# Rows of scale factors spread through memory by two transfers instead of transposes, and the last two groups of layer 2 moved up one tile

## The chip, the cores and the metric

One Trainium2 chip, one core. Times are device microseconds (us) from the run of the whole program; the profile is of one execution of it. TensorE multiplies matrices into PSUM, VectorE and ScalarE work on SBUF and PSUM, GpSimd on SBUF, and SyncE (SP) issues the transfers.

## The reference

Four layers on a batch of four images of 64 x 64 pixels with 128 channels: a gated convolution with attention (layer 0), self-attention between positions (layers 1 and 3) and a gated pair layer with a layer norm (layer 2). The change touches layers 1 and 3 only:

```
xs = x.reshape(B, C, h, R, w, R).transpose(0, 1, 3, 5, 2, 4).reshape(B, C*R*R, h, w)
q = xs.reshape(B, C*R*R, h*w)
energy = einsum('bci,bcj->bij', q, q)
d = sqrt(diagonal(energy))
attn = softmax(energy / (d[:, :, None] * d[:, None, :]), axis=-1)
out = gamma * einsum('bcj,bij->bci', q, attn) + xs
```

For each position i the sum over j is divided by the sum of its exponentials and multiplied by gamma: one factor per position, the same for all channels.

## The kernel before, in words

Layer 0 takes the first part of the span. Behind it come eight **passes**, y = 0 to 7 (`LAYERS`): layer 1 or layer 3 of one image each. A pass has 32 **tiles** t, so the program's tile is n = 32 y + t (`PER` = 32, `NT` = 256): 16 blocks of 128 positions j against the first half of the positions i (1024 columns), then the same 16 against the second half. The two halves are `h = 2 y + i`. Channels lie on partitions.

For each tile n the engines do this, each in a loop that is written by hand:
- TensorE: `energy(n)`, matmuls of `xn_planes` into a pair of PSUM banks (left out where a mirrored block exists: those tiles are light), and two tiles later `apply(n - 2)`, 12 matmuls of 512 columns (`pg<-`, lines L551 to L553) that add up the output in four PSUM banks.
- ScalarE: the exponential into `pexp` (L1069, L1070), then a rounded copy `Ph` (L1076), which waits for `apply(n - 2)`.
- VectorE: the remainder `pexp - Ph` (L1534, "the split"), which `apply(n)` waits for.

Between these, lists in `turns_first(n)` and `turns_last(n)` place everything else. "qt" transposes positions of the next pass (`positions` on TensorE, `positions_low` on VectorE, L1250); "rd" spreads the inverse norms by transposes (L558), and VectorE multiplies them in (`normalise`, L1260, then a low part, L1268); "z" does the scaling; "ra", "rb", "pt", "lg" and "oo" are layer 2. Layer 2 of an image runs inside the pass that follows its layer 1 (`hosted`: y = 1, 2, 5, 6), in eight groups that start at the tiles of `L2_START`; `OUT_STEP` has the tiles of their outputs. In those passes VectorE also makes sums over rows at tiles 0 and 2 (`sum_rows`, L1300), which TensorE's "ra" (L791) takes at tile 5.

All items that need PSUM share two pairs of banks in turn, in the order of the list `ORDER`. Before an item writes its pair, `pair_free` on TensorE waits until the item two places earlier has been read by its consumer.

The scaling, "z", twice in each pass: the sums of exponentials of a half are complete after tile 26 (first half) or 31 (second half). VectorE turns them into eight columns `gz` of 128 factors (`scale_factors`, at tile 27, or at tile 0 of the next pass). TensorE spreads these by eight transposes of a broadcast column (L558, `psum<-ident,gz`) into a pair of PSUM banks, a row of 1024 factors on every partition. VectorE multiplies the four parts of `stash` by it (L1289) and adds two of them to the image `xt` (L1293); GpSimd adds the other two (`add_rows`, L1652). It stands at tile 28 (`turns_first`) and at tile 2 (`turns_last`).

SP's queue holds, pass by pass, the small transfers that mirror blocks (`mirror`, in tiles 3 to 16) and the loads and stores of images.

Of the kernel before, what the change touches and what calls it, by code (L numbers as in the profile page):

```python
# [5 lines left out]
F32 = mybir.dt.float32  # L6
# [202 lines left out]


QUARTERS = [(0, 1), (2,), (3,)]
L2_START = [6, 8, 10, 12, 14, 17, 20, 23]
QT_STEP = [22, 28, 30]
OUT_STEP = [9, 11, 13, 15, 17, 20, 23, 26, 27]


def halves_of(i):
# [4 lines left out]
def turns_first(n):  # L222

    y, t = divmod(n, PER)
    items = []
    if 1 <= y < NL:
        items += [("rd", y, 1)] if t == 0 else [("qt", y, 3)] if t == 2 else [("rd", y, 2)] if t == 4 else []
    if y + 1 < NL:
        items += [("rd", y + 1, 0)] if t == 30 else []
    if y < NL and t == 28:  # L230
        items.append(("z", y, 0))
    if y < NL and hosted(y) is not None:
        items += [("ra", hosted(y), 0)] if t == 5 else []
        if t - 1 in L2_START:
            items.append(("lg", hosted(y), L2_START.index(t - 1)))
        if t in L2_START:
            items.append(("pt", hosted(y), L2_START.index(t)))
    return items


def turns_last(n):

    y, t = divmod(n, PER)
    items = []
    if y >= 1 and t == 2:
        items.append(("z", y - 1, 1))
    if y < NL and hosted(y) is not None:
        items += [("rb", hosted(y), 0)] if t == 5 else []
        if t in OUT_STEP:
            items.append(("oo", hosted(y), OUT_STEP.index(t)))  # L250
    if y + 1 < NL and t in QT_STEP:
        items.append(("qt", y + 1, QT_STEP.index(t)))
    return items


def pair_slots():
# [12 lines left out]
def build_program(nc, x, W1, b1, W2, b2, Wq, bq, Wk, bk, Wv, bv, W3, b3, gamma1,  # L269
                  Wleft, bleft, Wright, bright, Wgate, bgate, Weq, beq, Wout, bout, ln_scale, ln_bias, gamma3, out):  # L270
    y0 = nc.dram_tensor("after_layer0", (B, H, W, C), F32, kind="Internal").ap()
    ctx = ExitStack()
    with ctx:  # L273
        def keep(name, shape, dt=F32):
# [86 lines left out]
        Pl = pg[:, 2 * IHALF:4 * IHALF].rearrange("p (a n) -> p a n", a=2)  # L361
        slots = kept[:, :, :].rearrange("p (i t) n -> p i t n", t=TILES)

        def staged(y, k):

            return stash if k == 3 or (y, k) == (0, 0) else slots[:, (4, 2, 1, None, 4)[k]]
# [10 lines left out]
        w1_loaded, w2_loaded = sem("w1_loaded"), sem("w2_loaded")  # L377
        pool_set, dve_set, act_set = sem("pool_set"), sem("dve_set"), sem("act_set")
        out_sent = sem("out_sent")
        mirror_sent = [sem(f"mirror_sent{i}") for i in range(len(TURNED))]  # L380
        xt_loaded = [sem(f"xt_loaded{i}") for i in range(2)]
        names_a = """pads x_transposed elu_min elu_exp elu_read xeh_ready xe_ready c1_mm c1h_ready c1_ready
# [38 lines left out]
        def _(sp):  # L421
# [76 lines left out]
            def mirror(y, k):  # L498
# [14 lines left out]
                for u in range(4):  # L513
                    for a in range(4):
                        src = staged(y, k)[a * SQ:(a + 1) * SQ].rearrange("p t (k n) -> p (t k) n", n=P)[:, :, u * SQ:(u + 1) * SQ]
                        dst = to[u * SQ:(u + 1) * SQ].rearrange("p t (k n) -> p (t k) n", n=P)[:, :, a * SQ:(a + 1) * SQ]
                        sp.dma_start(dst, src).then_inc(mirror_sent[k], 16)

            def send(y, groups):
                b = batch(y)  # L520
                ob = out[b].rearrange("c (g h r) k -> g r c h k", r=R, h=8)
                for g in groups:
                    sp.wait_ge(S["x_pool"], 4 * y + g + 1)
                    sp.wait_ge(S["x_dve"], 4 * y + g + 1)
                    for r1 in range(R):
                        src = XTb[b % 2][r1:P:R, g * 8 * C:(g + 1) * 8 * C].rearrange("p (h k) -> p h k", k=C)
                        sp.dma_start(ob[g, r1], src).then_inc(out_sent, 16)

            sent = 0
            for y in range(NL + 1):  # L530
                if y >= 1 and LAYERS[y - 1][0] == 3:
                    send(y - 1, range(2, 4))
                    sent += 1
                    if batch(y - 1) + 2 < B:
                        sp.wait_ge(out_sent, OUT_SENT * sent)
                        load_batch(batch(y - 1) + 2)
                if y < NL:
                    for k in range(len(TURNED)):
                        mirror(y, k)
                    if LAYERS[y][0] == 3:  # L540
                        send(y, range(2))
            sp.wait_ge(out_sent, OUT_SENT * B)
# [654 lines left out]
        def _(dve):  # L1197
# [80 lines left out]
                dve.wait_ge(S["gz_step"], n + 2)  # L1278
                ts(gz_, gz_, bias[:, gcol:gcol + 1], None, ALU.mult).then_inc(S["gz_step"], 1)

            def scale_half(y, i, pair):
                h = 2 * y + i
                dve.wait_ge(S["stash_act"], 2 * h + 2)
                dve.wait_ge(S["stash_dve"], 2 * h + 2)
                for q in range(2):
                    dve.wait_ge(S["zrow_mm"], 2 * h + q + 1)
                    for r2 in range(R):
                        t = stash[:, 2 * r2 + q]
                        tt(t, t, psum[:, pair + q, :], ALU.mult).then_inc(S["scaled_ready"], 1)  # L1289
                for q in range(2):  # L1290
                    dve.wait_ge(S["scaled_ready"], 4 * h + 2 * q + 2)
                    xv = xtv(batch(y))[:, 1, (2 * i + q) * CHUNK:(2 * i + q + 1) * CHUNK]
# [81 lines left out]
            def turn(item):  # L1374
# [5 lines left out]
                elif kind == "rd":  # L1380
                    normalise(y, i, pair)
                elif kind == "z":
                    scale_half(y, i, pair)
                elif kind == "ra":
                    dve.wait_ge(S["ra_mm"], y + 1)
                    nc.vector.tensor_copy(rsum[:], psum[:, pair, 0:H]).then_inc(S["rs_ready"], 1)
# [132 lines left out]
            for n in range(NT + 3):  # L1519
# [17 lines left out]
                    pixels_out(NG - 1)  # L1537
                for item in turns_last(n):
                    turn(item)
                if t in (0, 2) and y < NL and hosted(y) is not None:  # L1540
                    sum_rows(y - 1, t // 2)

# [2 lines left out]
        def _(gp):  # L1545
# [131 lines left out]
            for n in range(NT + 3):  # L1677
# [9 lines left out]
                for kind, k, i in turns_first(n) + turns_last(n):  # L1687
                    if kind == "rd":
                        normalised_low(k, i)
                    elif kind == "z":  # L1690
                        add_rows(k, i)


POOL_IDENT = 2
# [41 lines left out]
```

## Time and profile before

| What | Value |
|---|---|
| median of 3 runs | 2571.63 us (2569.55 to 2580.17) |
| the profiled execution, its own time | 2580.86 us |
| its span, first to last instruction | 2579.1 us |
| TensorE busy | 2500.2 us (97%) |
| VectorE busy | 1469.6 us (57%) |
| ScalarE busy | 1238.9 us (48%) |
| GpSimd busy | 475.6 us (18%) |
| mean granted TensorE clock | 0.988 |

In the rows further down, a row of a timeline has the start in us, the busy time in us, the engine, the line, the operation, output and inputs, their shapes and the number of instructions merged into the row. A bracket at its end says how long the engine sat idle before and what ended that. The busy time of a matmul is modelled, and successive matmuls overlap, so the distance of two starts tells what one costs.

### The profile page before, as it was taken

To read this page: it belongs to the slowest core of one execution; us is meant where nothing else is said; L and a number is where in the kernel's file an instruction comes from. 1 tells how busy PE (TensorE), PEld (TensorE's weight loads), DVE (VectorE), ACT (ScalarE), POOL (GpSimd) and SP (SyncE) were. 2 spreads that over 40 slices of the span, in tenths; PEclk is the share of its full clock that TensorE was granted. 3 is DMA by queue.
4 is the path that set the end of the run, shared out by engine and by line. 5 is a ranking of instruction groups with operands and counts; after the bars stand their busy time and mean duration, and the time that the engine had idled before them with its cause. 6 is when DMAs were issued, how large, how long until landed. Compare 5 with 4: busy or idle time off the path is not lost. (4 is left out here: it accounts for less than half of the span.)

```text
span 2579.1 us, 34525 instructions
## 1 busy us (share of the span) xinstructions
PE 2500.2 (97%) x12772; PEld 1797.3 (70%) x12776; DVE 1469.6 (57%) x2291; ACT 1238.9 (48%) x2166; POOL 475.6 (18%) x463
## 2 busy tenths in 40 slices
PE   8999999999999999987999999999999999999998
PEld 6765556655566556643688878878888888787886
DVE  3355534556255643556546678676464567867744
ACT  3233443344333443335456465565564646646554
POOL 3110101010111001000001254252020214415401
PEclk9999999999999999988899999999999999999999
DMA  3000000000000000110140310403406022031151
GB/s 98 21 25 14 25 13 25 25 25 13 25 25 25 9 17 17 51 40 5 29 66 1 58 25 7 65 13 82 66 28 112 10 40 43 1 55 28 41 75 33
DMA packets 428934, 88.76 MB, mean 34 GB/s; under 512 B 343008, under 2 KB 428768, under 8 KB 428768
## 3 DMA queue, kind: packets, MB, share of 16 engines
q1 hardware_dynamic: 428768, 86.55, 17.3%
q8 instruction: 104, 1.70, 0.3%
q14 instruction: 62, 0.51, 0.1%
HBM read 27.78 MB, written 16.78 MB: 17 GB/s over the span
## 5 line engine op out<-in xcount | busy, mean ns | idle before, releaser
L1534 DVE TENSOR_TENSOR pg<-pexp,pg 128x1024 fp32r<-128x1024 f32 x256 | 339.1, 1324 | 374.5 <-ACT pg L1076 373.0
L1244 DVE TENSOR_REDUCE mpart<-psum 128x2 f32<-128x1024 f32 (+1 forms) x288 | 335.8, 1166 | 371.3 <-PE psum L658 294.7
L1021 ACT ACTIVATE prob<-psum 128x1024 f32<-128x1024 f32 (+1 forms) x288 | 282.2, 982 | 442.2 <-PE psum L690 308.7
L551 PE MATMUL psum<-pg,t_planes 128*128 128x512 f32 x1024 | 416.7, 407 | 3.5 <-DVE pg L1534 3.4
L1076 ACT ACTIVATE pg<-pexp 128x1024 fp32r<-128x1024 f32 x256 | 271.5, 1060 | 296.0 <-PE psum L553 294.9
L553 PE MATMUL psum<-pg,t_planes 128*128 128x512 f32 x1024 | 405.1, 396 | 0.0
L552 PE MATMUL psum<-pg,t_planes 128*128 128x512 f32 x1024 | 404.7, 395 | 0.0
L551 PE MATMUL psum<-planes,w2h 128*128 128x512 f32 x576 | 261.5, 454 | 0.0
L551 PE MATMUL psum<-xn_planes 128*128 128x512 f32 (+3 forms) x640 | 236.3, 369 | 0.6
L552 PE MATMUL psum<-xn_planes 128*128 128x512 f32 (+3 forms) x640 | 232.8, 364 | 0.0
L553 PE MATMUL psum<-xn_planes 128*128 128x512 f32 (+3 forms) x640 | 232.2, 363 | 0.0
L553 PE MATMUL psum<-planes,w2l 128*128 128x512 f32 x576 | 231.4, 402 | 0.0
L552 PE MATMUL psum<-planes,w2h 128*128 128x512 f32 x576 | 231.3, 402 | 0.0
L551 PEld LDWEIGHTS psum<-pg,t_planes 128*128 128x128 f32 x1024 | 192.7, 188 | 48.7 <-issue 8.3
L553 PEld LDWEIGHTS psum<-pg,t_planes 128*128 128x128 f32 x1024 | 192.3, 188 | 46.3
L552 PEld LDWEIGHTS psum<-pg,t_planes 128*128 128x128 f32 x1024 | 192.9, 188 | 39.2
L1070 ACT ACTIVATE pexp<-psum 128x1024 f32<-128x1024 f32 (+1 forms) x192 | 148.5, 773 | 120.2 <-PE psum L553 120.1
L551 PEld LDWEIGHTS psum<-planes,w2h 128*128 128x128 f32 x576 | 108.8, 189 | 94.3 <-issue 80.7
L658 PE MATMUL psum<-kop,qop 32*128 32x512 f32 (+1 forms) x576 | 142.6, 490 | 29.4 <-DVE mpart L1244 20.1
L716 PE MATMUL psum<-prob,vaug 128*32 128x512 f32 (+1 forms) x1152 | 162.4, 615 | 0.0
L658 PEld LDWEIGHTS psum<-kop,qop 32*128 32x128 f32 x576 | 54.6, 184 | 145.2 <-DVE mpart L1244 73.9
L690 PE MATMUL psum<-qop,kop 32*128 32x512 f32 (+1 forms) x576 | 143.2, 496 | 5.4 <-ACT prob L1021 4.5
(231 smaller groups left out, 4206.7 us busy)
## 6 DMA issues: line engine op xcount, KB each, us to landing
kept<-kept SPq DMA_DIRECT2D x496, 64.0 KB, 2.3
kept<-stash SPq DMA_DIRECT2D x144, 64.0 KB, 2.3
xin<-in_x SPq DMA_DIRECT2D x32, 256.0 KB, 3.2
obuf<-in_x SPq DMA_DIRECT2D x32, 256.0 KB, 2.8
after_layer<-obuf SPq DMA_DIRECT2D x32, 256.0 KB, 2.4
xt_a<-after_layer SPq DMA_DIRECT2D x4, 1024.0 KB, 7.4
xt_b<-after_layer SPq DMA_DIRECT2D x4, 1024.0 KB, 9.2
out_x<-xt_a SPq DMA_DIRECT2D x16, 256.0 KB, 2.6
```

Of the source, the lines that this page charges most:

```text
L551: mm(o, wh, xh, start=start, stop=False)
L552: mm(o, wh, xl, start=False, stop=False)
L553: return mm(o, wl, xh, start=False, stop=stop)
L658: last = mm(psum[:, bank + a, 0:width], qop[rows_, g % 3, t * P:(t + 1) * P], kop[rows_, kslot(key), 0:width], start=True, stop=True)
L690: last = mm(psum[:, exp_bank(g, i) + a, w0:], kop[rows_, kslot(key), (t0 + a) * P:(t0 + a + 1) * P], qop[rows_, g % 3, w0:], start=True, s ...
L716: last = mm(psum[q * G32:(q + 1) * G32, bP, w0:], vaug[:, (key % VSLOTS) * TILES + q, :], prob[:, (e + q // 2) % 4, q % 2, w0:], start=n = ...
L1021: a(prob[:, e % 4, :, w0:], psum[:, exp_bank(g, i):exp_bank(g, i) + 2, w0:], ACT.Exp).then_inc(S["exp_done"], 1)
L1070: a(pexp[:, n % 2, c1:], both[:, c1:], ACT.Exp, accum_out=zsum[:, ih, j:j + 1]).then_inc(S["p_ready"], 1)
L1076: a(Ph[:, n % 2], pexp[:, n % 2], ACT.Copy).then_inc(S["ph_ready"], 1)
L1244: red(mpart[:, 2 * tp:2 * tp + 2, kc], psum[:, bank:bank + 2, 0:width], AX.X, ALU.max).then_inc(S["s_drained"], 1)
L1534: tt(Pl[:, n % 2], pexp[:, n % 2], Ph[:, n % 2].bitcast(F32), ALU.subtract).then_inc(S["pl_ready"], 1)
```

## The change

For 15 of the 16 halves the row of factors no longer comes from TensorE. SP writes `gz` into memory, waits until that has landed, and loads the row from there into every partition, into a part of SBUF that is free at that time (`factor_row`, 1024 columns of slot 1 of `kept`). VectorE multiplies by the row in SBUF. The last half of all, `h = 15`, keeps its transposes. The scaling of the first half moves from the head of tile 28 to the end of tile 29 on VectorE and GpSimd; that of the second half stays at the end of tile 2. "z" leaves `ORDER` with the transposes. Groups 6 and 7 of layer 2 begin one tile earlier, and three of their outputs come one tile earlier.

```
-L2_START = [6, 8, 10, 12, 14, 17, 20, 23]
+L2_START = [6, 8, 10, 12, 14, 17, 19, 22]
 QT_STEP = [22, 28, 30]
-OUT_STEP = [9, 11, 13, 15, 17, 20, 23, 26, 27]
+OUT_STEP = [9, 11, 13, 15, 17, 20, 22, 25, 26]
...
-    if y < NL and t == 28:
-        items.append(("z", y, 0))
...
-    if y >= 1 and t == 2:
+    if y == NL and t == 2:
         items.append(("z", y - 1, 1))
...
+def scaled_at(n):
+    y, t = divmod(n, PER)
+    return [(y, 0)] if t == 29 and y < NL else [(y - 1, 1)] if t == 2 and 1 <= y < NL else []
...
+    factors = nc.dram_tensor("factors", (2 * NL, KT // 2 * P), F32, kind="Internal").ap()
...
+        factor_row = slots[:, 1].rearrange("p t n -> p (t n)")[:, 0:KT // 2 * P]
...
+            def spread_factors(y, i):
+                h = 2 * y + i
+                sp.wait_ge(S["gz_step"], 3 * h + 3)
+                sp.dma_start(factors[h].rearrange("(k p) -> p k", p=P), gz[:, 8 * i:8 * i + 8], allow_slow_non_contiguous=True).then_inc(factors_out, 16)
+                sp.wait_ge(factors_out, 16 * (h + 1))
+                if h >= 1:
+                    sp.wait_ge(S["scaled_ready"], 4 * h)
+                sp.dma_start(factor_row, bcast(factors[h], P, KT // 2 * P)).then_inc(factors_in, 16)
...
             for y in range(NL + 1):
+                if 1 <= y < NL:
+                    spread_factors(y - 1, 1)
...
                     for k in range(len(TURNED)):
                         mirror(y, k)
+                    spread_factors(y, 0)
...
-            def scale_half(y, i, pair):
+            def scale_half(y, i, row):
...
+                if h < 2 * NL - 1:
+                    dve.wait_ge(factors_in, 16 * (h + 1))
+                else:
+                    dve.wait_ge(S["zrow_mm"], 2)
                 for q in range(2):
-                    dve.wait_ge(S["zrow_mm"], 2 * h + q + 1)
                     for r2 in range(R):
                         t = stash[:, 2 * r2 + q]
-                        tt(t, t, psum[:, pair + q, :], ALU.mult).then_inc(S["scaled_ready"], 1)
+                        tt(t, t, row[:, q * CHUNK:(q + 1) * CHUNK], ALU.mult).then_inc(S["scaled_ready"], 1)
...
+                for k, i in scaled_at(n):
+                    scale_half(k, i, factor_row)
+                    add_half(k, i)
                 if t in (0, 2) and y < NL and hosted(y) is not None:
                     sum_rows(y - 1, t // 2)
...
+                for k, i in scaled_at(n):
+                    add_rows(k, i)
```

VectorE at the end of pass y = 0, from `scale_factors` at tile 27 on, before (`pg` is the split of a tile, `stash` the scaling, `xn` the normalising):

```order
L1275 TENSOR_REDUCE gz<-zsum 128x8
L1277 RECIPROCAL gz<-gz 128x8
L1279 TENSOR_SCALAR gz<-gz,bias 128x8
L1534 TENSOR_TENSOR pg<-pexp,pg 128x1024
L1289 TENSOR_TENSOR stash<-stash,psum 128x512 x4
L1293 TENSOR_TENSOR xt_a<-stash,xt_a 128x512 x2
L1534 TENSOR_TENSOR pg<-pexp,pg 128x1024
L1250 TENSOR_TENSOR t_planes<-psum,t_planes 128x512 x2
L1534 TENSOR_TENSOR pg<-pexp,pg 128x1024
L1260 TENSOR_TENSOR xn<-xt_b,psum 128x512 x4
L1268 TENSOR_TENSOR xn_planes<-xn,xn_planes 128x512 x2
L1534 TENSOR_TENSOR pg<-pexp,pg 128x1024
```

The same place in the changed kernel, whose line numbers are some 24 to 30 higher:

```order
L1299 TENSOR_REDUCE gz<-zsum 128x8
L1301 RECIPROCAL gz<-gz 128x8
L1303 TENSOR_SCALAR gz<-gz,bias 128x8
L1564 TENSOR_TENSOR pg<-pexp,pg 128x1024 x2
L1274 TENSOR_TENSOR t_planes<-psum,t_planes 128x512 x2
L1564 TENSOR_TENSOR pg<-pexp,pg 128x1024
L1316 TENSOR_TENSOR stash<-stash,kept 128x512 x4
L1323 TENSOR_TENSOR xt_a<-stash,xt_a 128x512 x2
L1284 TENSOR_TENSOR xn<-xt_b,psum 128x512 x4
L1292 TENSOR_TENSOR xn_planes<-xn,xn_planes 128x512 x2
L1564 TENSOR_TENSOR pg<-pexp,pg 128x1024
```

The scaling and its additions have moved behind the split of tile 29 and now stand between it and the normalising products of tile 30; the splits of tiles 27 and 28 have nothing between them.

SP's transfers of passes 0 and 1, before (each row of `kept` is a run of mirror transfers):

```order
L517 DMA kept<-stash 32x16x32 x16
L517 DMA kept<-kept 32x16x32 x32
L517 DMA kept<-stash 32x16x32 x16
L517 DMA kept<-kept 32x16x32 x64
L517 DMA kept<-stash 32x16x32 x16
```

And in the changed kernel:

```order
L527 DMA kept<-kept 32x16x32 x32
L527 DMA kept<-stash 32x16x32 x16
L527 DMA kept<-kept 32x16x32 x16
L533 DMA factors<-gz 128x8x1
L538 DMA kept<-factors 128x1024
L533 DMA factors<-gz 128x8x1
L538 DMA kept<-factors 128x1024
L527 DMA kept<-kept 32x16x32 x48
```

Four transfers for the two halves of pass 0 stand between the mirrors of pass 0 and those of pass 1.

## Rows read from the trace of the kernel before

**Rows 1.** Page, part 1: busy us, share of the span, instructions

```profile
PE   2500.2 (97%) x12772; PEld 1797.3 (70%) x12776; DVE 1469.6 (57%) x2291; ACT 1238.9 (48%) x2166; POOL 475.6 (18%) x463
```

**Rows 2.** Timeline of TensorE, pass y = 0, tiles 28, 31 and 0

```profile
1377.04 1.03 PE L558 MATMUL psum<-ident,gz 128*128 128x128 f32 x8
1377.83 0.48 PE L551 MATMUL psum<-pg,t_planes 128*128 128x512 f32 x1
...
1392.05 0.60 PE L861 MATMUL psum<-ident,kept 128*128 128x128 f32 x4
...
1396.26 0.40 PE L551 MATMUL psum<-xn_planes 128*128 128x512 f32 x1
```

**Rows 3.** Timeline of VectorE, pass y = 0, tiles 28 to 30

```profile
1377.78 2.48 DVE L1289 TENSOR_TENSOR stash<-stash,psum 128x512 f32<-128x512 f32 x4
1380.17 2.46 DVE L1293 TENSOR_TENSOR xt_a<-stash,xt_a 128x512 f32<-128x512 f32 x2
1382.56 1.21 DVE L1534 TENSOR_TENSOR pg<-pexp,pg 128x1024 fp32r<-128x1024 f32 x1
...
1387.41 1.22 DVE L1534 TENSOR_TENSOR pg<-pexp,pg 128x1024 fp32r<-128x1024 f32 x1 [2.15 <-ACT pg L1076]
1388.55 2.47 DVE L1260 TENSOR_TENSOR xn<-xt_b,psum 128x512 f32<-128x512 f32 x4
1390.94 2.58 DVE L1268 TENSOR_TENSOR xn_planes<-xn,xn_planes 128x512 fp32r<-128x512 f32 x2
1393.44 1.21 DVE L1534 TENSOR_TENSOR pg<-pexp,pg 128x1024 fp32r<-128x1024 f32 x1
1394.58 1.28 DVE L1250 TENSOR_TENSOR t_planes<-psum,t_planes 128x512 fp32r<-128x512 f32 x2
```

**Rows 4.** Timeline of TensorE, pass y = 1, tiles 26 to 0

```profile
1542.98 0.47 PE L551 MATMUL psum<-pg,t_planes 128*128 128x512 f32 x1 [0.85 <-DVE pg L1534]
...
1559.92 0.66 PE L861 MATMUL psum<-ident,kept 128*128 128x128 f32 x4 [0.71 <-DVE stash L1289]
...
1566.14 0.66 PE L861 MATMUL psum<-ident,kept 128*128 128x128 f32 x4 [1.59 <-DVE t_planes L1250]
...
1576.39 0.39 PE L551 MATMUL psum<-xn_planes 128*128 128x512 f32 x1
```

**Rows 5.** Timeline of TensorE, pass y = 1, tiles 2 to 5

```profile
1413.64 1.03 PE L558 MATMUL psum<-ident,gz 128*128 128x128 f32 x8
1414.71 0.33 PE L551 MATMUL psum<-xn_planes 128*128 128x128 f32 x1
...
1428.69 1.00 PE L791 MATMUL psum<-rowpair,xpart 128*128 128x64 f32 x8
```

**Rows 6.** Timeline of VectorE, pass y = 1, tiles 27 and 29

```profile
1551.19 0.41 DVE L1279 TENSOR_SCALAR gz<-gz,bias 128x8 f32<-128x8 f32 x1
...
1566.01 1.21 DVE L1534 TENSOR_TENSOR pg<-pexp,pg 128x1024 fp32r<-128x1024 f32 x1
```

**Rows 7.** Two lines of VectorE: durations in ns (min/median/max), first and last start

```profile
L1289 DVE TENSOR_TENSOR stash<-stash,psum x64: 646/678/689, 1377.8 to 2571.8; 128x512 f32<-128x512 f32 x64
...
L1293 DVE TENSOR_TENSOR xt_a<-stash,xt_a x16: 677/1308/1860, 1380.2 to 2441.1; 128x512 f32<-128x512 f32 x16
```

**Rows 8.** Timeline of GpSimd, pass y = 0, tile 28

```profile
1378.90 2.58 POOL L1652 TENSOR_TENSOR xt_a<-stash,xt_a 128x512 f32<-128x512 f32 x2
```

**Rows 9.** Timeline of VectorE, pass y = 1, tiles 2 to 4

```profile
1416.76 2.44 DVE L1289 TENSOR_TENSOR stash<-stash,psum 128x512 f32<-128x512 f32 x4
...
1421.14 3.87 DVE L1300 TENSOR_REDUCE xpart<-xt_a 128x128 f32<-128x1024 f32 x2
...
1426.69 1.25 DVE L1260 TENSOR_TENSOR xn<-xt_b,psum 128x512 f32<-128x512 f32 x2
```

**Rows 10.** Transfers by issue: count, KB of one, median us to landing

```profile
kept<-kept SPq DMA_DIRECT2D x496, 64.0 KB, 2.3
...
obuf<-in_L_conv_W SPq DMA_DIRECT2D x1, 576.0 KB, 5.3
```

More of the change, by code:

```diff
@@ L379, in build_program @@
         out_sent = sem("out_sent")
+        factors_out, factors_in = sem("factors_out"), sem("factors_in")
         mirror_sent = [sem(f"mirror_sent{i}") for i in range(len(TURNED))]
@@ L1284, in scale_half, with add_half @@
                 dve.wait_ge(S["stash_dve"], 2 * h + 2)
+                if h < 2 * NL - 1:
+                    dve.wait_ge(factors_in, 16 * (h + 1))
+                else:
+                    dve.wait_ge(S["zrow_mm"], 2)
                 for q in range(2):
-                    dve.wait_ge(S["zrow_mm"], 2 * h + q + 1)
                     for r2 in range(R):
                         t = stash[:, 2 * r2 + q]
-                        tt(t, t, psum[:, pair + q, :], ALU.mult).then_inc(S["scaled_ready"], 1)
+                        tt(t, t, row[:, q * CHUNK:(q + 1) * CHUNK], ALU.mult).then_inc(S["scaled_ready"], 1)
+            def add_half(y, i):
+                h = 2 * y + i
                 for q in range(2):
@@ L1382, in turn @@
                 elif kind == "z":
-                    scale_half(y, i, pair)
+                    scale_half(y, i, psum[:, pair:pair + 2, :].rearrange("p a n -> p (a n)"))
                 elif kind == "ra":
@@ L1539, in _ @@
                     turn(item)
+                for kind, k, i in turns_first(n) + turns_last(n):
+                    if kind == "z":
+                        add_half(k, i)
+                for k, i in scaled_at(n):
+                    scale_half(k, i, factor_row)
+                    add_half(k, i)
                 if t in (0, 2) and y < NL and hosted(y) is not None:
```

## The prediction, made before the changed kernel ran

> **What bounds it now.** I read the page first: TensorE is busy for 97% of the span [rows 1], so time is won by taking work or waits off TensorE and lost by giving it new waits. Then I read the timelines of TensorE and VectorE at the end of a pass, where the change moves work. Ends of matmuls are modelled, so I follow starts, above all that of the first matmul of the next pass's tile 0, at 1396.26 [rows 2]. At such a place one looks not for the busier engine but for how far VectorE is ahead. It ends the four normalising products of tile 30 (L1260) when the next instruction starts, at 1390.94 [rows 3]; tile 31 begins on TensorE at 1392.05 [rows 2] and writes the PSUM pair that these products read (`pair_free` waits for the item two earlier in `ORDER`, which is "rd"). The lead is 1.1 us. The next is smaller: `positions_low` of tile 30 (L1250) ends at 1394.58 + 1.28 = 1395.86 [rows 3], and tile 0 takes that pair at 1396.26. The four passes that carry layer 2 (hosting passes: y = 1, 2, 5, 6) have no lead at all: there TensorE waits 0.85 us in the loop of tile 26, 0.71 before tile 29 and 1.59 before tile 30 [rows 4].
>
> **Transposes removed.** 15 of the 16 groups of eight go. At tile 28 the group starts at 1377.04 and the next matmul at 1377.83: 0.79 us [rows 2]. At tile 2 it is 1413.64 to 1414.71: 1.07 us [rows 5]. Together 8 x 0.79 + 7 x 1.07 = 13.8 us, but only where TensorE doesn't wait soon after.
>
> **Scaling moved from the head of tile 28 to the tail of tile 29.** Four products (L1289) and two additions (L1293) take VectorE from 1377.78 to 1382.56, 4.78 us [rows 3]. TensorE pays nothing for them there: VectorE had only just caught up with ScalarE, and its next work, the split of tile 28 (L1534), could hardly have begun earlier. At the new place they stand right in front of the normalising products of tile 30, behind the split of tile 29. That split can't come earlier than by what TensorE saves before it, since its input is ScalarE's copy, which waits for a product of TensorE. Call the length of scaling and adding S. In a pass without layer 2 (y = 0, 3, 4) VectorE then runs without a pause: split of tile 29 ends at 1387.41 + 1.22 - 0.79 = 1387.84, S, four normalising products 2.39 (1388.55 to 1390.94), two low parts L1268 2.50, split of tile 30 1.14, `positions_low` 1.28, each by the distance of starts in [rows 3]. Tile 0 starts at 1387.84 + S + 7.31 = 1395.15 + S against 1396.26: S - 1.11 late. Already at S = 4.78 TensorE would wait 3 us before tile 31, where it had a lead.
>
> In a hosting pass the split of tile 29 starts at 1566.01 and takes 1.21 [rows 6]. TensorE reaches it earlier by the transposes (0.79), by the wait before tile 29 (0.71), which was for the scaling itself, and by the wait of 0.85 (below): 1567.22 - 2.35 = 1564.87. Tile 0 starts at 1564.87 + S + 7.31 = 1572.18 + S against 1576.39 [rows 4]: S - 4.21 late. The 1.59 is in this: it is a wait that is replaced. The last pass has no next one; it only gains 0.79.
>
> **What S becomes.** The factor was read from PSUM and is now read from SBUF, so the products read two tensors of SBUF. With one operand in PSUM they take 646 to 689 ns, always; the additions, with both in SBUF, 677 to 1860 [rows 7]. GpSimd adds its half of the rows meanwhile: two additions in 2.58 us from 1378.90 [rows 8]. They overlap VectorE's additions for 1.31 us (1380.17 to 1381.48), and the pair of additions takes 2.39 where two undisturbed ones take 2 x 0.60 (0.60 is the distance of the products): 1.19 lost in 1.31 shared, nine tenths. GpSimd starts after the first product, so now nearly all of its 2.58 us lies beside VectorE instructions of that form. S = 6 x 0.60 + 0.9 x 2.58 = 5.9. Bounds: 4.78, if products aren't slowed by what slows additions, and 3.6 + 2.58 = 6.2. The Trainium skill (GPSIMD Engine Reference, Key points) says that GpSimd shares its SBUF interfaces with VectorE and contends with those VectorE instructions that have two SBUF inputs. By that rule the products are slowed as the additions are; the trace agrees for the additions and shows no such product yet. With the rule the sum below is +20.2, without it +6.3.
>
> **Scaling at tile 2** stays where it was on VectorE, and takes 4.38 today (1416.76 to 1421.14) [rows 9]; by the same sum 5.9. In hosting passes two long sums (L1300) and the normalising products of tile 4 follow. These end at 1426.69 + 1.25 = 1427.94 [rows 9], and TensorE's row sums (L791), which need their PSUM pair, start at 1428.69 [rows 5]: a lead of 0.75. Without the transposes TensorE is there at 1427.62, and the products end at 1427.94 + 1.52 = 1429.46: 0.77 later than today. The 1.07 is given back. Bounds: -0.75 (S unchanged) to +1.07 (S = 6.2). In y = 3, 4 and 7 there are no sums and VectorE is far ahead: -1.07 each.
>
> **The two transfers.** In a hosting pass the factors are ready at 1551.19 + 0.41 = 1551.6 [rows 6] and needed at 1564.87, so 13.3 us are there. The first transfer writes 1024 pieces of 4 bytes. The nearest row is a transfer of 512 pieces of 128 bytes, 2.3 us to landing [rows 10]; I take 2.3 to 4.6. The second moves 512 KB; a load of 576 KB took 5.3, a bound from above, and 2.3 is one from below. Sum 4.6 to 9.9: hidden. SP's next mirrors wait for tile 3 anyway, so nothing queues behind.
>
> **Groups 6 and 7 of layer 2 one tile earlier.** Their work is the same, so only waits count. The 0.85 us is TensorE waiting for a split (L1534) [rows 4]. With both groups earlier, GpSimd's parts of them come earlier too and no longer lie beside that split, so I count the 0.85 as gone. Against it stands that group 6's weights now follow its transposes without a tile's energies between. Bounds: 0.85 either way, four times.
>
> **Sum** against the profiled execution (2580.86 us, 2579.1 of it span). Tile 0 after y = 0, 3, 4: 3 x (5.9 - 1.11) = 14.4. After y = 1, 2, 5, 6: 4 x (5.9 - 4.21) = 6.8. Tile 2 in hosting passes: 4 x 0.77 = 3.1. Other transposes: -3 x 1.07 - 0.79 = -4.0. Total +20.2 us. With S at its lower end: 11.0 + 2.3 - 3.0 - 4.0 = +6.3; at the upper: 15.3 + 8.0 + 4.3 - 4.0 = +23.5. The median of the three runs, 2571.63, is 9 us under the profiled one; I add the change to the median: 2571.63 + 20.2 = 2591.8. A change under 0.5% (12.9 us) can't be told from none here.
>
> **Rivals.** *The products aren't slowed* (S = 4.78): +6.3, 2577.9, no change that shows. For it: products are untouched in every row so far. Against it: those had an operand in PSUM. With one S at all places the sum is 11 S - 44.7, so it decides at S = 5.2, where that passes 12.9.
> *The boundary doesn't bind*, faster: if the waits before tiles 31 and 0 didn't appear, the 13.8 us would come in full, and in hosting passes the 0.85, 0.71 and 1.59 would go: 13.8 + 4 x 3.15 = 26.4, so 2545.2. It needs VectorE to end the normalising products before 1391.26 in y = 0, 3.7 us earlier than even the short S allows. I see no room for that.
> *The factors come late*, still slower: if the two transfers take over 13.3 us, each us more is a us at the seven ends of passes; at 15 us 12 us on top, 2604. Against it: 9.9 at most by the rows. The Trainium skill speaks for it (DMA: Bandwidth & Descriptors, Rules for kernel authors): a strided last dimension lowers to one descriptor per element, and here it is the first transfer's. No run here shows such a store yet.
>
> **How the numbers follow.** Forecast 0.62, products not slowed 0.26, boundary not binding 0.06, late factors 0.06. The likeliest is 2591.8; the slower cases by themselves span 2585 to 2606. The range reaches down over the +6.3 with some 4 us for the spread of the runs, 2574, and up over +23.5 and part of the late case, 2606. Slower takes the forecast (but for 0.02 under the limit) and the late factors: 0.66; within 0.5% 0.28; faster 0.06.
>
> **What would show it.** Right: TensorE waits some 5 us before tile 31 of y = 0, 3, 4, put down to the normalising products; VectorE's products of 0.6 us stretched to 1 and more while GpSimd adds; the two reductions of `gz` (tiles 27 and 0) about 5 us further apart in those passes than today; row sums waiting at tile 5 in hosting passes. Wrong: a lead left before tile 31, products at 0.68 beside GpSimd, or VectorE waiting for a transfer ahead of the scaling.

## The result, and the profile after

The changed kernel takes 2630.22 us in the median of 4 runs (2624.08 to 2631.48), the kernel before 2573.14 beside it; the ratio is 1.0209, 95% interval 1.0191 to 1.0228. It is slower, as forecast, but by 2.1% where 0.8% was forecast, and outside the range. The profiled execution took 2629.58 us, 2627.9 of it span: 48.8 more than before, where the sum was 20.2.

The page's first part after. TensorE has 120 instructions less (15 groups of eight transposes) and nearly the same busy time as before [rows 1], some of it now at a lower clock (below); what was added besides is time in which it waits.

```profile
PE 2502.9 (95%) x12652; PEld 1799.4 (68%) x12656; DVE 1474.2 (56%) x2291; ACT 1239.4 (47%) x2166; POOL 477.5 (18%) x463
```

The end of pass y = 0 first: VectorE's timeline after, scaling (L1316), adding (L1323) and the start of the normalising products (L1284), which answers to [rows 3].

```profile
1385.73 3.60 DVE L1316 TENSOR_TENSOR stash<-stash,kept 128x512 f32<-128x512 f32 x4
1389.26 2.37 DVE L1323 TENSOR_TENSOR xt_a<-stash,xt_a 128x512 f32<-128x512 f32 x2
1391.56 2.46 DVE L1284 TENSOR_TENSOR xn<-xt_b,psum 128x512 f32<-128x512 f32 x4
```

S is 1391.56 - 1385.73 = 5.83 us, against the 5.9 of the sum. TensorE's timeline at the same place, answering to [rows 2], shows the wait before tile 31 and the first matmul of tile 0:

```profile
1394.08 0.76 PE L885 MATMUL psum<-ident,kept 128*128 128x128 f32 x4 [4.68 <-DVE xn L1284]
...
1399.92 0.39 PE L575 MATMUL psum<-xn_planes 128*128 128x512 f32 x1
```

That is the wait of some 5 us that was to be seen. But from tile 31 to tile 0 it is now 5.84 us, where the same matmuls took 4.21 before [rows 2].

A pass that carries layer 2, y = 1. VectorE's timeline after, with the factors, the split of tile 29 and the scaling (it answers to [rows 6]):

```profile
1558.03 0.23 DVE L1303 TENSOR_SCALAR gz<-gz,bias 128x8 f32<-128x8 f32 x1
...
1568.47 1.23 DVE L1564 TENSOR_TENSOR pg<-pexp,pg 128x1024 fp32r<-128x1024 f32 x1 [2.17 <-ACT pg L1100]
1571.88 3.59 DVE L1316 TENSOR_TENSOR stash<-stash,kept 128x512 f32<-128x512 f32 x4 [2.19 <-DMA kept<-factors]
```

VectorE waits 2.19 us for the second transfer. SP's queue after shows why, with the start of each transfer's issue:

```profile
1558.29 0.37 SPq L533 DMA_DIRECT2D factors<-gz  x1
1567.87 0.33 SPq L538 DMA_DIRECT2D kept<-factors  x1
```

The second is issued 9.6 us after the first, since it waits for the store to land. The list of transfers after (count, size of one, median us from issue to landing):

```profile
kept<-factors SPq DMA_DIRECT2D x15, 512.0 KB, 3.9
factors<-gz SPq DMA_DIRECT2D x15, 4.0 KB, 9.9
```

TensorE's timeline of y = 1 after (answering to [rows 4]), again tile 31 and tile 0, 6.77 us apart:

```profile
1580.21 1.11 PE L885 MATMUL psum<-ident,kept 128*128 128x128 f32 x4 [6.93 <-DVE xn L1284]
1586.98 0.39 PE L575 MATMUL psum<-xn_planes 128*128 128x512 f32 x1
```

The table of stretches over that place has the length, then the busy time of TensorE, its weight loads, VectorE, ScalarE and GpSimd, then TensorE's granted clock:

```profile
1573.00:1580.00 7.00, 0.28 (x3) 0.09 (x1) 7.00 (x9) 1.60 (x3) 3.88 (x3) 0.67 0.00 0
1580.00:1584.00 4.00, 3.79 (x16) 3.60 (x17) 4.00 (x5) 4.00 (x13) 2.06 (x2) 0.50 0.00 0
1584.00:1588.00 4.00, 4.00 (x16) 3.16 (x15) 0.98 (x2) 2.11 (x7) 1.02 (x1) 0.80 0.01 4
```

The granted clock falls to 0.50, the lower of its two levels (1.2 GHz), during the wait, and tile 31 begins at that level. All seven ends have such a stretch. At y = 0 it begins only 0.4 us behind the start of tile 31 and lasts 3.4 us; at the others it begins in the wait and lasts 6.8 us (y = 3, 4) or 10.2 us (y = 1, 2, 5, 6).

Last, tile 4. TensorE's timeline of y = 1 after has a wait there that was not forecast, and GpSimd's shows the work to which it belongs:

```profile
1426.72 0.62 PE L582 MATMUL psum<-ident,rd 128*128 128x128 f32 x4 [1.36 <-ACT pexp L1094]
```

```profile
1421.14 1.69 POOL L1688 TENSOR_TENSOR xt_a<-stash,xt_a 128x512 f32<-128x512 f32 x1 [15.10 <-DVE stash L1316]
1423.46 1.68 POOL L1688 TENSOR_TENSOR xt_a<-stash,xt_a 128x512 f32<-128x512 f32 x1 [0.63 <-DVE stash L1316]
1425.11 1.47 POOL L1660 TENSOR_TENSOR rd<-d,half 128x4 f32<-128x4 f32 x1
```

The profile names ScalarE's exponentials, but the transposes read `rd`, which GpSimd writes (L1660) until 1426.58, 0.14 before they start. Before, both additions ran in 2.58 us without a pause and `rd` was done at 1421.49, ahead of TensorE.

**A yardstick.** The first reduction of `gz` stands at tile 27, the second at tile 0 of the next pass. The distance of their starts, "the end" of a pass, holds the whole boundary; from the second to the next first is "the rest". It reads VectorE; where TensorE's place at tile 0 differs, the text says so. Each kernel's trace gives these (us):

| kernel | ends of y = 0, 3, 4 | ends of y = 1, 2, 5, 6 | rest, y = 1, 2, 5, 6 | rest, y = 3, 4, 7 |
|---|---|---|---|---|
| before | 26.23 to 26.24 | 28.16 to 28.17 | 151.97 to 152.02 | 123.85, 123.53, 122.61 |
| after | 31.87, 32.47, 32.69 | 31.91, 32.30, 32.56, 32.19 | 155.09 to 155.15 | 125.18, 124.07, 123.54 |
| tables alone | 26.23 to 26.24 | 23.15 to 23.18 | 153.76 to 153.79 | 123.57, 123.80, 122.57 |

Executions also differ by some microseconds ahead of the first pass (its first reduction starts between 1361 and 1374 in these traces), which the ends and rests leave out.

### The profile page after: what moved, and what is told of

Same layout as the page of the kernel before. It is cut to its first block, busy times and chain, and to the rows that moved or that the text cites. A ratio compares the mean times of both kernels' runs of the same rounds, so it can differ in the third digit from the quotient of the medians.

```text
span 2627.9 us, 34318 instructions
## 1 busy us (share of the span) xinstructions
PE 2502.9 (95%) x12652; PEld 1799.4 (68%) x12656; DVE 1474.2 (56%) x2291; ACT 1239.4 (47%) x2166; POOL 477.5 (18%) x463
## 4 chain that ended last, share of the span: by engine, by line
PE 78%; DVE 10%; ACT 4%; DMA 3%; issue 3%; SPq 2%; POOL 0%; DVEq 0%; ACTq 0%; POOLq 0%
PE psum L575 21%; PE psum L576 19%; PE psum L577 19%; PE psum L740 5%; PE psum L682 4%; SPq L527 2%; DMA factors<-gz 2%; DVE mpart L1268 2%; DVE stash L1316 2%; PE psum L714 1%; PE psum L640 1%; ACT prob L1045 1%; DMA kept<-factors 1%; PE psum L756 1%; ACT pg L1100 1%
## 5 line engine op out<-in xcount | busy, mean ns | idle before, releaser
L1564 DVE TENSOR_TENSOR pg<-pexp,pg 128x1024 fp32r<-128x1024 f32 x256 | 318.6, 1245 | 409.4 <-ACT pg L1100 407.8
L575 PEld LDWEIGHTS psum<-pg,t_planes 128*128 128x128 f32 x1024 | 195.5, 191 | 48.2 <-issue 4.8
L577 PEld LDWEIGHTS psum<-pg,t_planes 128*128 128x128 f32 x1024 | 194.5, 190 | 47.2
L576 PEld LDWEIGHTS psum<-pg,t_planes 128*128 128x128 f32 x1024 | 195.2, 191 | 39.8
```

What stands on the lines that cost most here:

```text
L575: mm(o, wh, xh, start=start, stop=False)
L576: mm(o, wh, xl, start=False, stop=False)
L577: return mm(o, wl, xh, start=False, stop=stop)
L1564: tt(Pl[:, n % 2], pexp[:, n % 2], Ph[:, n % 2].bitcast(F32), ALU.subtract).then_inc(S["pl_ready"], 1)
```

## The experiments

Ratios are to the kernel before on the same chip; the interval is 95%. "Theory" is mine after the result: S as forecast, a late store, half clock behind the waits, and GpSimd's inverse norm behind its additions. In the expectations "as it is" and 1.021 stand for the changed kernel.

**The tables alone.** The kernel before with the two new lists of steps:

```diff
-L2_START = [6, 8, 10, 12, 14, 17, 20, 23]
+L2_START = [6, 8, 10, 12, 14, 17, 19, 22]
-OUT_STEP = [9, 11, 13, 15, 17, 20, 23, 26, 27]
+OUT_STEP = [9, 11, 13, 15, 17, 20, 22, 25, 26]
```

> The kernel before with nothing changed but the two tables (groups 6 and 7 of layer 2 one tile earlier); transposes and scaling stay. Theory (the tables did no harm; the loss comes from the scaling and its transfers): the waits of 0.85, 0.71 and 1.59 us of hosting passes go or shrink, the new wait of 0.83 us before group 6's weights stays, so 4 x 0.8 to 4 x 2.3 us faster: 2564 to 2570, ratio 0.996 to 0.999. Rival (the moved groups cost time by themselves): slower, ratio above 1.002.

Measured: 2566.66 us, ratio 0.9949 (0.9932 to 0.9967), faster than both kernels. VectorE's timeline of y = 1 in this kernel, the two reductions of `gz`:

```profile
1550.81 0.20 DVE L1275 TENSOR_REDUCE gz<-zsum 128x8 f32<-128x32 f32 x1
...
1573.96 0.20 DVE L1275 TENSOR_REDUCE gz<-zsum 128x8 f32<-128x32 f32 x1
```

The end is 23.15 us where it was 28.17, with no wait of TensorE left in it; the rest is 1.8 longer, as the last group's output now stands ahead of tile 27. Net 3.2 per pass: not the 0.85 alone but all of 0.85 + 0.71 + 1.59 = 3.15 went. So the tables gain 13 us, and by the medians the rest of the change costs not 57 but 70 (63.4 between the two profiled executions). The changed kernel is compared with this one below.

**Group 7 alone moved** (the kernel before with `L2_START` ending 20, 22 and `OUT_STEP` 23, 25, 26).

> The kernel before with only group 7 of layer 2 and the outputs behind it one tile earlier; group 6 stays at tile 20. Theory: the wait of 0.83 us at tile 20 is group 6's and does not come; the waits at tiles 26 and 28 to 30 of hosting passes shrink as in the run with both groups: 4 x 1.6 to 4 x 3.1 us faster, ratio 0.995 to 0.9975. Rival (the waits at the end of a hosting pass are the scaling's own, not the last output's): ratio 0.999 to 1.001.

Measured: 2564.18 us, 0.9944 (0.9928 to 0.9960): the same gain. Group 6 adds nothing to it.

**Old tables in the changed kernel.**

> The changed kernel with the two tables as before: the transfers and the moved scaling alone. Theory: nearly all of the loss stays, ratio 1.018 to 1.024, since the tables change hosting passes by a us or two each. Rival (the moved groups are part of the loss): ratio 1.015 or less.

Measured: 2628.52 us, 1.0196 (1.0177 to 1.0215). With the transfers the tables make no difference that shows: the ends of y = 1, 2, 5, 6 are 1.4 to 1.9 us longer than in the changed kernel, the rests 1.7 to 1.8 shorter. VectorE's chain sets the ends there, so work moved out of them on TensorE only becomes waiting.

**A faster store.** The changed kernel; each partition writes its eight factors as one piece of 32 bytes. The factors then stand in another order, so the rows are scaled by the wrong ones.

```diff
-sp.dma_start(factors[h].rearrange("(k p) -> p k", p=P), gz[:, 8 * i:8 * i + 8], ...)
+sp.dma_start(factors[h].rearrange("(p k) -> p k", p=P), gz[:, 8 * i:8 * i + 8])
```

> The changed kernel, but the first transfer writes the 8 factors of a partition next to one another (128 pieces of 32 bytes in place of 1024 of 4): the factors reach the products in a wrong order, the work is the same. Theory (the late factors are one of four prices): the store lands in 2 to 3 us in place of 9.9, VectorE no longer waits for the load in hosting passes (2.2 to 2.8 us, four times), and TensorE's half clock there gets shorter: 10 to 15 us faster than the changed kernel, ratio 1.015 to 1.017. Rival (the slow store is the main cause): ratio 1.008 or less.

Measured: 2610.47 us, 1.0140 (1.0119 to 1.0161), a little under the ratio expected. The list of transfers of this kernel, and TensorE's wait before tile 31 of y = 1:

```profile
factors<-gz SPq DMA_DIRECT2D x15, 4.0 KB, 1.4
```

```profile
1568.45 1.11 PE L885 MATMUL psum<-ident,kept 128*128 128x128 f32 x4 [4.68 <-DVE xn L1284]
```

The store lands in 1.4 us, VectorE doesn't wait, and the ends of y = 1, 2, 5, 6 are 29.13 to 29.39: 2.8 to 3.2 shorter each, 12.0 in all. Those of y = 0, 3, 4 stay (31.83 to 32.62). The late store is 12 us of the miss: 9.5 of VectorE's waits (2.10 to 2.83 each), most of the rest a shorter stretch at half clock (6.8 us for 10.2).

The slow store's packets are not what takes the time. In the changed kernel's trace all 1024 of them run from 0.9 to 1.8 us behind the issue, and the store lands some 7 to 9 us later; here the 128 packets are mostly through by 1.0 us, and it lands 0.4 later. So the time passes between the last packet and the landing. Why it does, and whether the 4 bytes or the number of pieces brings it on, no run separates.

**One half at a time.** The changed kernel with only the second half (tile 2) by transfers, the first scaled at tile 28 from transposes:

```diff
 def scaled_at(n):
-    return [(y, 0)] if t == 29 and y < NL else [(y - 1, 1)] if t == 2 and 1 <= y < NL else []
+    return [(y - 1, 1)] if t == 2 and 1 <= y < NL else []
...
```

> The changed kernel, but the first half of each pass is scaled at tile 28 from transposes, as before; only the second half (tile 2) comes by transfers. Both tables are the new ones, so its basis is the run with the tables alone (0.995 of the kernel before). Theory: the ends of passes come back to the 26.2 and 23.2 us (between the two reductions of gz) of the tables alone, and what is left is the wait for GpSimd's inverse norm at tile 4, about 1.2 us net in each of seven passes, 8 us: ratio 0.998, and no stretch at half clock. By the prediction's terms (tile 2: 4 x 0.77 - 3 x 1.07, nothing) it stays at 0.995. Rival, the rest of the loss sits at tile 2 as well: 1.005 and over.

Measured: 2568.72 us, 0.9970 (0.9958 to 0.9982). Ends of 26.2 and 23.1 to 23.2, no half clock in them, and the rests of the changed kernel (155.12 to 155.18). As the theory had it. And the other way round, only the first half by transfers (`scaled_at` keeps `(y, 0)` at tile 29):

> The changed kernel, but the second half is scaled at tile 2 from transposes, as before; only the first half (tile 29) comes by transfers. New tables. Theory: the whole loss at the ends of passes stays (31.9 to 32.7 us between the reductions of gz, 53 us over the tables alone) and the wait at tile 4 goes: ratio 1.015 to 1.017. By the prediction's terms, without late factors and half clock, the ends of passes cost 21 us over the kernel before: 1.008.

Measured: 2629.20 us, 1.0201 (1.0185 to 1.0216), more than either expectation. The rests are those of the tables alone (153.69 to 153.80), as expected. But VectorE's timeline of y = 1 shows the factors later still:

```profile
1573.18 3.59 DVE L1315 TENSOR_TENSOR stash<-stash,kept 128x512 f32<-128x512 f32 x4 [3.74 <-DMA kept<-factors]
```

The wait is 3.74 where it was 2.19 (the load's median is 4.8 here, 3.9 before), and the ends are up to 34.0. The transfers' time scatters, and with the store on the path that scatter is paid; the stretch at half clock scatters with it (tile 31 to tile 0 takes 5.9 to 7.3 us).

**GpSimd's inverse norm first.** The changed kernel; at tile 2 GpSimd computes `rd` ahead of its additions.

```diff
-if kind == "qt" and i >= 1:
+if kind == "qt" and i >= 1 and not (i == 3 and 1 <= k < NL):
     inverse_norm(k, i - 1)
 ...
+for kind, k, i in turns_first(n):
+    if kind == "qt" and i == 3:
+        inverse_norm(k, 2)
 for k, i in scaled_at(n):
     add_rows(k, i)
```

> The changed kernel with one thing moved: GpSimd computes its inverse norm for tile 4 (y = 1 to 7) ahead of its additions at tile 2, not behind them. Theory: TensorE's wait of 1.4 us before the transposes of tile 4, and its like in seven passes, was for that inverse norm, which the additions had delayed; it goes, and 8 to 14 us come back: ratio 1.015 to 1.018. Rival: the wait is for ScalarE's exponentials, to which the profile puts it down, or the additions, now later, delay something as long: 1.021 as it is.

Measured: 2625.41 us, 1.0194 (1.0178 to 1.0211): 0.0015 lower than the changed kernel, with overlapping intervals, so half a miss. TensorE's timeline of y = 1 in this kernel:

```profile
1419.90 0.60 PE L582 MATMUL psum<-ident,rd 128*128 128x128 f32 x4
...
1427.80 1.10 PE L815 MATMUL psum<-rowpair,xpart 128*128 128x64 f32 x8 [1.78 <-DVE xn L1284]
```

The wait at tile 4 is gone, so it was GpSimd's and not ScalarE's. In y = 3, 4, 7 the rests fall to 123.48, 122.52 and 121.91, 4.9 less together. In the passes with layer 2 they stay (155.18 to 155.26), since the row sums now wait instead, 1.78 us: this is the wait that the prediction put there (from 1427.62 to 1429.46, 1.84). One had covered the other. The ends are 3.7 us longer in all than in the changed kernel, as VectorE waits longer for its factors (3.1 to 3.5 us in the passes with layer 2), so little of the 4.9 is left in the run's time.

**The operand alone.** The kernel before, everything in its place; only the scaling products read `xn` in SBUF, other numbers of the same size, so the rows are scaled by something else than the factors.

```diff
-tt(t, t, psum[:, pair + q, :], ALU.mult)
+tt(t, t, xn[:, q, :], ALU.mult)
```

> The kernel before, all of it in its place, transposes too; only the products that scale read their second operand from SBUF (other numbers of the same size, so the rows are scaled by something else than the factors). Theory: the products stretch beside GpSimd as in the changed kernel and S goes from 4.8 to about 5.9; the ends of passes have cover for it in y = 0, 3, 4 and hardly any in y = 1, 2, 5, 6, and tile 2 and GpSimd's inverse norm come later: +5 to +15 us, ratio 1.002 to 1.006. Rival, the form of the operand costs nothing: 1.000, S at 4.8.

Measured: 2601.52 us, 1.0097 (1.0082 to 1.0113), more than expected. VectorE's timeline of y = 0 in this kernel:

```profile
1377.27 3.71 DVE L1289 TENSOR_TENSOR stash<-stash,xn 128x512 f32<-128x512 f32 x4
1380.90 2.40 DVE L1293 TENSOR_TENSOR xt_a<-stash,xt_a 128x512 f32<-128x512 f32 x2
1383.22 1.21 DVE L1534 TENSOR_TENSOR pg<-pexp,pg 128x1024 fp32r<-128x1024 f32 x1
```

S is 5.95, from the form of the operand alone, and costs 0.2 there (end 26.42). Of the time, 12.5 us go in the ends of the passes with layer 2, now 29.67 to 33.15, and 7.7 in the rests. GpSimd's timeline of y = 1 shows how such an end grows:

```profile
1559.13 5.15 POOL L1669 TENSOR_TENSOR xt_a<-xt_a,rstd 128x512 f32<-128x512 f32 x1
1564.37 1.28 POOL L1671 TENSOR_TENSOR xt_a<-xt_a,ln_b 128x512 f32<-128x512 f32 x1
1565.60 2.55 POOL L1652 TENSOR_TENSOR xt_b<-stash,xt_b 128x512 f32<-128x512 f32 x2
1568.11 2.62 POOL L1624 TENSOR_TENSOR rd<-d,half 128x8 f32<-128x8 f32 x1
```

Here VectorE's four products ran undisturbed in 2.49 us, and GpSimd's own product beside them took 5.15 instead of 1.04; its inverse norm came 3.2 us later against the first reduction of the pass, and TensorE waited 3.79 for it. So does it at y = 2 and 5. At y = 6 the products are slowed instead: S is 7.73, and TensorE waits 2.64 us for them. So the contention is paid by either engine.

The same wait of 3.8 us at y = 5, 2 and 1 is followed by no stretch at half clock, by one of 3.4 us and by one of 6.8, and these ends are 30.37, 31.93 and 33.15: here half clock costs 1.6 and 2.8 us.

**The place alone.** The kernel before; transposes and scaling of the first half stand at tile 29, factors from PSUM as before.

> The kernel before with one thing moved: the first half's transposes and its scaling stand at tile 29, not at tile 28 (factors from PSUM as before, old tables, no transfers). Theory: S stays at 4.8, and the place alone costs: in y = 0, 3, 4 the boundary comes S - 1.1 + 0.8 = 3.7 to 4.5 us later, in y = 1, 2, 5, 6 1.4 to 2.2, together 17 to 22, and the half clock behind the new waits some 7 more: ratio 1.008 to 1.011. Without half clock 1.006 to 1.0085. Rival, VectorE has room behind tile 29 and the place costs nothing: 1.000.

Measured: 2588.23 us, 1.0044 (1.0029 to 1.0059), under both forecasts and over the rival's 1.000. VectorE's timeline of y = 0 in this kernel:

```profile
1379.41 2.47 DVE L1289 TENSOR_TENSOR stash<-stash,psum 128x512 f32<-128x512 f32 x4
1381.80 2.05 DVE L1293 TENSOR_TENSOR xt_a<-stash,xt_a 128x512 f32<-128x512 f32 x2
1383.77 2.47 DVE L1260 TENSOR_TENSOR xn<-xt_b,psum 128x512 f32<-128x512 f32 x4
```

S is 4.36 (the additions stretch less than at tile 28), and the end of y = 0 is 29.46: 3.22 longer, where S - 1.11 is 3.25. I had added 0.8 for the transposes, which stand behind what the split waits for. TensorE waits 2.62 us at each of the seven ends, and six of them see no half clock; the table of stretches has it at y = 3 only, whose end is 30.54, 1.08 longer than at y = 0:

```profile
1896.00:1900.00 4.00, 3.60 (x14) 3.22 (x15) 4.00 (x6) 1.06 (x2) 1.51 (x2) 0.57 0.24 72
```

**Store and inverse norm mended together.**

> The changed kernel with two mends at once: the store of the factors in 128 pieces of 32 bytes (the factors then stand in another order, so the rows are scaled by the wrong ones of them), and GpSimd's inverse norm for tile 4 ahead of its additions. Theory: no wait for a transfer is left, the wait at tile 4 is gone in y = 3, 4, 7 and turns into the predicted wait of the row sums (1.8 us) in the others: the prediction's terms plus half clock, ratio 1.011 to 1.013. Rival: the two losses hid one another and the ratio stays at the 1.014 of the store alone.

Measured: 2608.18 us, 1.0120 (1.0099 to 1.0140), at the middle of what was expected; the rival's 1.014 is at the interval's edge, but the trace decides for the two being separate: the ends of y = 1, 2, 5, 6 are 29.05 to 29.11 and the rests of y = 3, 4, 7 123.23, 122.76 and 121.59.

**GpSimd's additions later.** The changed kernel; at the end of a pass GpSimd adds behind its low part of tile 30, when VectorE has scaled.

```diff
-for k, i in scaled_at(n):
+for k, i in (scaled_at(n) if n % PER == 2 else scaled_at(n - 1) if n % PER == 30 else []):
     add_rows(k, i)
```

> The changed kernel; GpSimd adds the rows of the first half not beside VectorE's products at tile 29 but behind its own low part of tile 30. Theory: with GpSimd quiet S falls from 5.8 to 6 x 0.6 = 3.6, so the seven ends of passes are 2.2 us shorter each, and a little less of them runs at half clock: 15 to 20 us less than the changed kernel, ratio 1.013 to 1.015. Rivals: products with both operands in SBUF are slow by themselves (S near 5.8 and 1.021 as it is); or the additions, now beside the split of tile 30, delay that as much, 1.018 and over.

Measured: 2623.56 us, 1.0176 (1.0158 to 1.0195): less gained than expected. VectorE's timeline of y = 1 in this kernel:

```profile
1562.21 2.50 DVE L1316 TENSOR_TENSOR stash<-stash,kept 128x512 f32<-128x512 f32 x4 [3.71 <-DMA kept<-factors]
1564.62 1.29 DVE L1323 TENSOR_TENSOR xt_b<-stash,xt_b 128x512 f32<-128x512 f32 x2
1565.83 2.47 DVE L1284 TENSOR_TENSOR xn<-xt_a,psum 128x512 f32<-128x512 f32 x4
```

S is 3.62, as the theory had it, so products with both operands in SBUF are as fast as any when GpSimd is quiet. In y = 1, 1.5 of the 2.2 us gained went again, since the factors came that much later. The second rival shows as well: beside the additions, now behind the scaling, the split of tile 30 takes 2.31 to 2.34 us at all seven ends, 1.21 in the changed kernel, so another 1.1 of the gain went there.

**All three mended.**

> The changed kernel with all three mends: store in pieces of 32 bytes (factors in another order, so the rows are scaled by the wrong ones), GpSimd's inverse norm first at tile 2, its additions of the first half behind its low part of tile 30. Theory: what is left over the tables alone is S - 1.1 = 2.5 us at seven ends of passes, 1.4 at tile 2 of four, less half clock since the waits are short: ratio 1.004 to 1.008, still slower than the kernel before. Rival: without its three misses the change gains, 0.995 and less.

Measured: 2596.68 us, 1.0072 (1.0055 to 1.0089): within what was expected, and still slower than before. TensorE's timeline of y = 3 in this kernel:

```profile
1912.67 0.66 PE L885 MATMUL psum<-ident,kept 128*128 128x128 f32 x4 [2.48 <-DVE xn L1284]
1918.59 0.50 PE L575 MATMUL psum<-xn_planes 128*128 128x512 f32 x1 [1.49 <-DVE t_planes L1274]
```

At y = 2, 3, 4 the clock holds; the same wait of 2.48 at y = 0, 1, 5, 6 is followed by half clock. Two stretches of the same length behind that wait, y = 1 and y = 2:

```profile
1576.00:1580.00 4.00, 3.30 (x15) 3.21 (x16) 4.00 (x5) 4.00 (x11) 4.00 (x3) 0.61 0.00 0
1759.00:1763.00 4.00, 3.60 (x23) 3.20 (x24) 4.00 (x4) 4.00 (x12) 4.00 (x4) 1.00 0.02 4
```

The ends differ by 0.9 us (3.34 to 3.40 over the tables alone with half clock, 2.43 to 2.47 without), but TensorE doesn't: counted from the first reduction, its first matmul of tile 0 starts at 27.21 us at y = 0 and at 27.22 at y = 3, and by tile 1 the two kinds of end are equally late. The half clock costs nothing there, because where the clock holds TensorE waits another 1.5 us for VectorE before tile 0.

That wait is GpSimd's doing again. Tile 0 is 3.4 to 3.5 us late at all seven ends, where S - 1.11 with S = 3.62 is 2.51, since the moved additions lie beside the split of tile 30. GpSimd's timeline and VectorE's at y = 3:

```profile
1914.49 4.00 POOL L1688 TENSOR_TENSOR xt_b<-stash,xt_b 128x512 f32<-128x512 f32 x2
```

```profile
1915.01 2.33 DVE L1564 TENSOR_TENSOR pg<-pexp,pg 128x1024 fp32r<-128x1024 f32 x1
```

The split takes 1.1 us more than the 1.21 of [rows 3], and `positions_low`, for which TensorE waits, stands behind it. So half of what a quiet GpSimd gave to S was lost one step later: the contention was moved, not mended.

## Why the prediction was wrong, step by step

Against the tables alone the prediction's terms and the spans of the profiled executions (2627.9 - 2564.5 = 63.4) compare so. The tables' 3.15 per pass was part of the prediction's 4.21, which leaves 1.06:

| place | predicted | measured |
|---|---|---|
| ends of y = 0, 3, 4 | 3 x (5.9 - 1.11) = 14.4 | 5.63 + 6.24 + 6.46 = 18.3 |
| ends of y = 1, 2, 5, 6 | 4 x (5.9 - 1.06) = 19.4 | 8.76 + 9.13 + 9.39 + 9.01 = 36.3 |
| the seven rests | 4 x 0.77 - 3 x 1.07 = -0.1 | 8.2 |
| last pass from tile 27 to the end | -0.8 | +0.8 |
| ahead of the first pass | 0 | -0.2 |
| sum | 32.9 | 63.4 |

- **What bounds it, and the scaling moved**: right. With the place alone, where the clock holds, the first matmul of tile 0 is 3.14 us later at y = 0, and S - 1.11 is 3.25. In the changed kernel VectorE's chain is right too: counted from the first reduction of `gz` (at 1370.54 after, 1372.51 before), it ends `positions_low` of tile 30 at 28.31 us, and 1395.15 + S is 28.47. What came on top at y = 0 is TensorE's own (the clock, below). With all mended the chain is 1.1 us longer than the formula's, by the split of tile 30.
- **What S becomes**: right in size, 5.83 for 5.9, and the rival of undisturbed products falls. The loss isn't spread, though: at y = 0 one of the four products and one of the two additions take 1.8 us, one for each of GpSimd's additions (1.7), and the other four take 0.68. The operand alone gives 5.95, a quiet GpSimd 3.62. The Trainium skill (GPSIMD Engine Reference, Key points) has the two engines contend for SBUF where VectorE reads two inputs from it; the trace agrees, 5.83 us beside GpSimd's additions and 3.62 without them.
- **The two transfers**: this step failed, "Sum 4.6 to 9.9: hidden". The store alone took 9.9 where I took 2.3 to 4.6, and store and load together 13.6 (1558.26 to 1571.88). The time for them was not 13.3 but 11.4 (1558.26 to 1569.69): I let tile 29 come earlier by the tables, but not that they move the last group's output to before the factors. Worth 12.0 us by the run with the faster store. In y = 0, 3, 4 the same transfers were just in time, so a late one costs four ends and not the seven that the rival counted. I had bounded 1024 pieces of 4 bytes by the time of 512 pieces of 128, a row of half the count, and gave late factors a chance of 0.06. The Trainium skill (DMA: Bandwidth & Descriptors, Rules for kernel authors) has one descriptor per element for a strided last dimension, which I cited and then underweighted; the trace agrees on the count (1024 packets of 4 bytes for one store).
- **A term that was missing: the clock.** I priced the waits, not what follows them. With the fast store the ends of y = 1, 2, 5, 6 are still 4.9 us above the terms and the ends of y = 0, 3, 4 are 3.9, together some 9; every one of them has a stretch at half clock. It is TensorE that is late there: with the fast store it takes 5.84 to 6.62 us from tile 31 to tile 0, where it took 4.21 before, and starts tile 0 without a wait, 1.1 to 1.9 us after VectorE has ended `positions_low`. In the trace before, TensorE's longest waits there are of 1.6 us [rows 4], and the granted clock stays at 1.00.
- **Scaling at tile 2**: the formula was right, the place wrong. I followed VectorE to the row sums but not GpSimd, whose additions wait for VectorE's products and whose inverse norm stands behind them. It binds first, at tile 4. Measured 8.2 for -0.1; in it is a wait at the change of halves (1.08 us at y = 3, 0.44 at y = 7) that no term had and whose cause stays open. With the inverse norm first the predicted wait of the row sums appears (1.78 for 1.84), and behind it, as in the changed kernel, one more of 0.56 for the copy of the sums (L820 waits for L1416), which no term had.
- **Transposes removed**: the instructions went, their time didn't come back where TensorE waits. In the last pass the 0.79 was counted as gained; there the scaling stands ahead of the split of tile 30, TensorE waits 1.40 us for that split, and the last end and the tail cost 0.8.
- **Groups 6 and 7**: the 0.85 was rightly counted as gone. The tables alone gain 13 us, but at ends that VectorE sets that is no gain.

The three gaps, 12.0 (store), about 9 (clock) and 8.3 (the rests, most of it tile 4), with 1.6 at the tail make 30.9 of the missing 30.5. That the forecast was right about "slower" is the place and S; nearly half of the 63.4 us came by terms that it lacked or had far too small. Mending the first and third, and moving the contention, left the kernel at 1.0072, and the place of the scaling alone loses 11 us, so no form tried here gains on the kernel with the tables alone, 0.995.

Left open: why the clock falls behind waits of 2.5 to 3.8 us at some ends and not at others, and what holds up the landing of the slow store.

## What to carry to other kernels

A transfer that replaces an engine's work is hidden only if its time to landing fits the time from the value's birth to its use, both read from the order after the change. A row of other pieces is no bound for that time: 512 pieces of 128 bytes within SBUF took 2.3 us, 1024 of 4 bytes to memory 9.9. Where a step makes one engine later, follow every engine that shares its semaphores, the quiet one too: here GpSimd's next instruction bound first. A new wait of TensorE of several microseconds can cost more than its length, so look at the granted clock behind it, and at whether another engine would have kept TensorE waiting anyway.

## What the runs showed of the hardware

- The same 4 KB took 9.9 us to memory as 1024 pieces of 4 bytes and 1.4 as 128 pieces of 32 bytes; the 1024 packets were through within 1.8 us of the issue.
- TensorE's granted clock fell to 0.50 (1.2 GHz) at all seven ends with waits of 4.68 to 7.58 us in the changed kernel, at four of seven with 2.48 us, at one of seven with 2.62 us and at two of three with 3.8 us. Where ends of one kernel with and without it can be compared it cost 1.1 us (place alone), 1.6 and 2.8 (operand alone) and nothing (all mended).
- Contention between VectorE and GpSimd hits either: a product of 0.68 us at 1.80 (after, y = 0), a split of 1.21 at 2.33 (all mended), or a GpSimd product of 1.04 at 5.15 with VectorE's products undisturbed. The Trainium skill (SBUF — State Buffer, Who interferes with whom) has a VectorE instruction with two inputs in SBUF contend with a GpSimd instruction that reads SBUF; all three cases agree, and in the last GpSimd's one instruction outlasted VectorE's four products.
